# One quad first at the start of a four-layer graph stack

**Profile.** One profiled execution on the slowest core, in us unless ns is written; L12 is line 12 of the kernel. 1 busy time (PEld: TensorE's weight loads), 2 busy tenths in 40 slices (PEclk: granted clock), 3 DMA queues, 4 the chain that ended last, 5 costly groups with the idle time before them and its releaser, 6 DMA issues.

```text
span 773.1 us, 12576 instructions
## 1 busy us (share of the span) xinstructions
PE 703.1 (91%) x4198; PEld 591.3 (76%) x4198; DVE 600.1 (78%) x1461; ACT 521.4 (67%) x1083; POOL 298.9 (39%) x423
## 2 busy tenths in 40 slices
PE   3899799989999988989999989989999988989897
PEld 2678588778888767878788767878878867868665
DVE  4698997888978967888977976788986787876343
ACT  5566677578777757767877867667777657657544
POOL 4212424563334343463344332574333232542420
PEclk9999999999999999999999999999999999999999
DMA  6520011100000020400000020210000000110001
GB/s 154 136 59 1 2 45 20 49 2 4 5 4 1 1 58 12 126 28 3 6 3 1 1 58 1 69 42 4 7 3 1 1 0 1 55 55 7 7 1 55
DMA packets 47623, 21.08 MB, mean 27 GB/s; under 512 B 9032, under 2 KB 47560, under 8 KB 47560
## 3 DMA queue, kind: packets, MB, share of 16 engines
q1 hardware_dynamic: 47560, 20.29, 9.8%
HBM read 15.27 MB, written 4.19 MB: 25 GB/s over the span
## 4 chain that ended last, share of the span: by engine, by line
PE 42%; DVE 30%; ACT 12%; POOL 9%; issue 5%; DMA 1%; DVEq 0%; SPq 0%; POOLq 0%; ACTq 0%
PE bank L405 7%; PE bank L407 7%; PE bank L406 7%; PE bank L400 5%; DVE zd L1327 4%; DVE hd L1339 4%; DVE h L1331 4%; POOL rstd L938 3%; DVE bank L1353 3%; DVE rh L1350 3%; ACT bank L910 2%; ACT xn L713 2%; PE bank L613 2%; DVE h_hi L1334 2%; ACT g_hi L893 2%
## 5 line engine op out<-in xcount | busy, mean ns | idle before, releaser
L954 POOL TENSOR_TENSOR h_lo<-h,h_hi 128x512 fp32r<-128x512 f32 x64 | 81.8, 1279 | 334.2 <-DVE h_hi L1334 334.2
L405 PE MATMUL bank<-h_hi,whh_hi 128*128 128x512 f32 x240 | 107.8, 449 | 13.4 <-DVE rh L1350 12.6
L1350 DVE SCALAR_TENSOR_TENSOR rh<-bank,rh 128x512 f32<-128x512 f32 x80 | 54.9, 687 | 66.9 <-ACT bank L904 66.8
L405 PE MATMUL bank<-g_hi,wc_hi 128*128 128x512 f32 x240 | 103.6, 432 | 0.7 <-DVE h L1331 0.3
L407 PE MATMUL bank<-h_lo,whh_hi 128*128 128x512 f32 x240 | 96.8, 403 | 0.0
L406 PE MATMUL bank<-h_hi,whh_lo 128*128 128x512 f32 x240 | 96.6, 403 | 0.0
L406 PE MATMUL bank<-g_hi,wc_lo 128*128 128x512 f32 x240 | 94.8, 395 | 0.0
L407 PE MATMUL bank<-g_lo,wc_hi 128*128 128x512 f32 x240 | 94.7, 395 | 0.0
L400 PEld LDWEIGHTS bank<-edge,hn 128*128 128x128 f32 x640 | 84.5, 193 | 10.3 <-DVE edge L1053 3.1
L713 ACT ACTIVATE xn<-x_res,shift,rstd 128x128 f32<-128x128 f32 x128 | 55.8, 486 | 50.2 <-POOL shift L940 50.0
L400 PE MATMUL bank<-edge,hn 128*128 128x128 f32 x640 | 85.3, 276 | 2.9 <-DVE edge L1053 2.9
(11 more groups left out here) (169 smaller groups left out, 1631.6 us busy)
## 6 DMA issues: line engine op xcount, KB each, us to landing
x_in<-in_x SPq DMA_DIRECT2D x8, 512.0 KB, 5.5
adj_in<-in_adj SPq DMA_DIRECT2D x8, 512.0 KB, 4.9
x_res<-in_x SPq DMA_DIRECT2D x16, 256.0 KB, 2.8
out_x<-x_res SPq DMA_DIRECT2D x16, 256.0 KB, 2.3
xz<-x_res SPq DMA_DIRECT2D x16, 50.0 KB
w_sb<-in_L_gnn_W SPq DMA_DIRECT2D x1, 640.0 KB, 5.6
w_sb<-in_L_gnn_W SPq DMA_DIRECT2D x5, 128.0 KB, 5.6
rows<-in_adj SPq DMA_DIRECT2D x32, 0.6 KB
```

The source lines that it names most:

```text
L405: nc.tensor.matmul(dst[:], w_hi, m_hi, start=start, stop=False)
L954: nc.gpsimd.tensor_tensor(h_lo[q][:], h[q][:], h_hi[q][:].bitcast(f32), ALU.subtract).then_inc(sem["h_lo_new"], 1)
L1350: nc.vector.scalar_tensor_tensor(rh[:], R_BANK[:], 1.0, rh[:], ALU.add, ALU.mult).then_inc(sem["rh_ready"], 1)
```

**Starting point.**

| what | value |
| --- | --- |
| time, median of 3 runs | 774.82 us (773.11 to 776.09) |
| profiled execution, its own time | 774.86 us |
| profiled execution, its span | 773.1 us |
| TensorE (PE) busy | 703.1 us, 91% of the span |
| VectorE (DVE) busy | 600.1 us, 78% |
| ScalarE (ACT) busy | 521.4 us, 67% |
| GpSimd (POOL) busy | 298.9 us, 39% |
| mean granted TensorE clock | 0.989 |
| chain that ended last, by engine | PE 42%, DVE 30%, ACT 12%, POOL 9%, issue 5%, DMA 1% |

**Computes.**

```python
h = jnp.maximum(_layernorm(x, axis=-1), 0.0)
x = x + _L0_gnn_ref(h, adj, nodemask, L0_gnn_weight, L0_gnn_w_ih, L0_gnn_w_hh, L0_gnn_b_ih, L0_gnn_b_hh)
...
A = (adj != 0).astype(x.dtype)
h = x
for l in range(weight.shape[0]):                 # 5 layers
    m = jnp.einsum('bnd,de->bne', h, weight[l])
    agg = jnp.einsum('bij,bid->bjd', A, m)
    h = _gru_cell(agg, h, w_ih, w_hh, b_ih, b_hh)
return h * mask[..., None]
```

**Change tried.** The loads come in another order and other sizes: quad 0 of `x` (one transfer of a quad), the weights of the folds and of the state products, quad 1, two biases, the adjacency of quad 0, three small weights, then quads 2 and 3 and the rest of the adjacency. Ahead of the loop, quad 0 alone gets its norm, its turn, its halves and its edges, together with fold 0; quad 1 gets its norm and turn and quad 2 its norm. The norm of quad 3, and turns, halves and edges of the quads 1 to 3, are put into slots 0 to 4, and the folds 1 to 4 move from the slots 1 to 4 to the slots 4 to 7. Ten of the weights' turns wait for three transfers in place of eight; three others follow after the first aggregation. The diff, cut:

```diff
@@ -278,17 +279,27 @@
...
-            load_x(0)
+            def load_first(dst, src, graphs, loaded):
+                sp.dma_start(dst[:, graphs], src[graphs].rearrange("b n d -> n b d")).then_inc(sem[loaded], 16)
...
+            load_first(x_in, x, cols(0), "x_first")
+            w = sem["fold_weights_loaded"]
+            sp.dma_start(wih_nat[:], w_ih.rearrange("(g c) e -> c g e", g=3)).then_inc(w, 16)
+            sp.dma_start(conv_nat[:], conv_w.rearrange("l d e -> d l e")).then_inc(w, 16)
+            sp.dma_start(whh_nat[:], w_hh.rearrange("(g c) e -> c g e", g=3)).then_inc(w, 16)
+            load_first(x_in, x, cols(1), "x_second")
...
-            sp.dma_start(conv_nat[:], conv_w.rearrange("l d e -> d l e")).then_inc(w, 16)
-            sp.dma_start(wih_nat[:], w_ih.rearrange("(g c) e -> c g e", g=3)).then_inc(w, 16)
-            sp.dma_start(whh_nat[:], w_hh.rearrange("(g c) e -> c g e", g=3)).then_inc(w, 16)
+            sp.dma_start(bih[:], b_ih.rearrange("(g c) -> c g", g=3)).then_inc(w, 16)
+            sp.dma_start(bhh[:], b_hh.rearrange("(g c) -> c g", g=3)).then_inc(w, 16)
+            load_first(adj_in, adj, cols(0), "adj_first")
...
-            sp.dma_start(bih[:], b_ih.rearrange("(g c) -> c g", g=3)).then_inc(w, 16)
-            sp.dma_start(bhh[:], b_hh.rearrange("(g c) -> c g", g=3)).then_inc(w, 16)
...
-            load_adjacency(0)
+            for q in (2, 3):
+                load_first(x_in, x, cols(q), "x_loaded")
+            load_first(adj_in, adj, cols(1), "adj_loaded")
+            load_first(adj_in, adj, slice(HALF, RG), "adj_loaded")
...
@@ -415,24 +428,23 @@
...
-            pe.wait_ge(sem["weights_loaded"], 16 * N_EARLY)
+            pe.wait_ge(sem["fold_weights_loaded"], 16 * N_FOLD)
...
-            for i in range(3):
-                nc.tensor.transpose(bank[3][:, i * 128:(i + 1) * 128], whh_nat[:, i, :], ident[:])
...
-            nc.tensor.transpose(bank[5][:, 0:128], conv_nat[:, 4, :], ident[:])
-            nc.tensor.transpose(bank[5][:, 128:256], w3_nat[:], ident[:])
-            nc.tensor.transpose(bank[5][:, 256:256 + B], mask_nat[:], ident[0:B, 0:B]).then_inc(sem["w_turned"], 1)
-            for q in range(QUADS):
-                turn_first_norm(0, q)
+            for i in range(3):
+                last = nc.tensor.transpose(bank[3][:, i * 128:(i + 1) * 128], whh_nat[:, i, :], ident[:])
+            last.then_inc(sem["w_turned"], 1)
+            turn_first_norm(0, 0)
...
             def fold(l):
...
-                elif l < 3:
+                elif l == 1:
+                    pe.wait_ge(sem["hx_ready"], 3)
+                elif l == 2:
...
@@ -440,6 +452,12 @@
...
+            def turn_other_weights():
+                pe.wait_ge(sem["weights_loaded"], 16 * N_EARLY)
+                nc.tensor.transpose(bank[5][:, 0:128], conv_nat[:, 4, :], ident[:])
+                nc.tensor.transpose(bank[5][:, 128:256], w3_nat[:], ident[:])
+                nc.tensor.transpose(bank[5][:, 256:256 + B], mask_nat[:], ident[0:B, 0:B]).then_inc(sem["w_turned"], 1)
...
             def keep_busy(r, products):
...
@@ -615,8 +633,10 @@
...
             def beside(slot):
-                if 1 <= slot < LAYERS:
-                    fold(slot)
+                if slot in (1, 3):
+                    turn_first_norm(0, 2 + slot // 2)
+                if FOLD_FROM <= slot < FOLD_FROM + LAYERS - 1:
+                    fold(slot - FOLD_FROM + 1)
...
@@ -664,7 +684,9 @@
...
             turn_h(0)
+            turn_first_norm(0, 1)
...
+            turn_other_weights()
             for n in range(ALL):
...
@@ -693,6 +715,8 @@
...
+                else:
+                    pe.wait_ge(sem["w_turned_read"], 2)
...
@@ -734,16 +758,13 @@
...
-            for q in range(QUADS):
-                norm_relu(0, 0, q, x_in, x_in)
-            for q in range(QUADS):
-                first_h(0, q)
+            norm_relu(0, 0, 0, x_in, x_in)
+            first_h(0, 0)
+            norm_relu(0, 0, 1, x_in, x_in)
...
             def folded_hi(l):
...
-            folded_hi(0)
...
             def l1_read_turned(r, q):
...
@@ -838,8 +859,12 @@
...
             def beside(slot):
-                if 1 <= slot < LAYERS:
-                    folded_hi(slot)
+                if slot in (1, 3):
+                    first_h(0, 2 + slot // 2)
+                if slot == 0:
+                    norm_relu(0, 0, 3, x_in, x_in)
+                if FOLD_FROM <= slot < FOLD_FROM + LAYERS - 1:
+                    folded_hi(slot - FOLD_FROM + 1)
...
@@ -893,7 +918,10 @@
...
+            folded_hi(0)
+            first_h(0, 1)
             aggregate_hi(0)
+            norm_relu(0, 0, 2, x_in, x_in)
             for n in range(ALL):
...
@@ -994,6 +1022,10 @@
...
             def beside(slot):
+                if slot == 0:
+                    power(0, 0, 3)
+                if slot in (0, 2, 4):
+                    first_low_half(0, slot // 2 + 1)
...
@@ -1018,10 +1050,10 @@
...
-            for q in range(QUADS):
-                power(0, 0, q)
-            for q in range(QUADS):
-                first_low_half(0, q)
+            power(0, 0, 0)
+            power(0, 0, 1)
+            first_low_half(0, 0)
+            power(0, 0, 2)
...
@@ -1046,7 +1078,9 @@
...
             def edges(r, q):
-                if q == 0:
+                if r == 0 and q == 0:
+                    dve.wait_ge(sem["adj_first"], 16)
+                elif q == 0 or (r == 0 and q == 1):
...
@@ -1119,30 +1153,26 @@
...
-            dve.wait_ge(sem["x_loaded"], 32)
-            for q in range(QUADS):
-                graph_stats(0, q, x_in)
-                mean_variance(0, 0, q)
-            dve.wait_ge(sem["weights_loaded"], 16 * N_EARLY)
-            dve.wait_ge(sem["consts"], 1)
-            nc.vector.tensor_tensor(brz2[:], bih[:, 0:2], bhh[:, 0:2], ALU.add).then_inc(sem["dve_turns"], 1)
-            dve.wait_ge(sem["dve_turns"], 1)
-            nc.vector.tensor_scalar(brz[:], brz2[:], 0.5, None, ALU.mult)
+            dve.wait_ge(sem["x_first"], 16)
+            graph_stats(0, 0, x_in)
+            mean_variance(0, 0, 0)
+            dve.wait_ge(sem["x_second"], 16)
+            graph_stats(0, 1, x_in)
+            mean_variance(0, 0, 1)
             dve.wait_ge(sem["w_turned"], 1)
             nc.vector.tensor_copy(wihT[:], bank[2][:, 0:384].rearrange("e (g c) -> e g c", g=3))
+            nc.vector.tensor_copy(convT[:, 0:4, :], quad(bank[4])).then_inc(sem["w_turned_read"], 1)
...
-            nc.vector.tensor_copy(convT[:, 0:4, :], quad(bank[4]))
-            nc.vector.tensor_copy(convT[:, 4, :], bank[5][:, 0:128])
-            nc.vector.tensor_copy(w3T[:], bank[5][:, 128:256])
-            nc.vector.tensor_copy(mask_all[:], bank[5][:, 256:256 + B])
+            dve.wait_ge(sem["dve_turns"], 1)
+            nc.vector.tensor_tensor(whh_lo[:], bank[3][:, 0:384].rearrange("e (g c) -> e g c", g=3),
+                                    whh_hi[:].bitcast(f32), ALU.subtract)
+            split_first(0, 0)
+            edges(0, 0)
+            dve.wait_ge(sem["weights_loaded"], 16 * N_EARLY)
+            nc.vector.tensor_tensor(brz2[:], bih[:, 0:2], bhh[:, 0:2], ALU.add).then_inc(sem["dve_turns"], 1)
...
-            nc.vector.tensor_tensor(whh_lo[:], bank[3][:, 0:384].rearrange("e (g c) -> e g c", g=3),
-                                    whh_hi[:].bitcast(f32), ALU.subtract).then_inc(sem["w_turned_read"], 1)
...
+            nc.vector.tensor_scalar(brz[:], brz2[:], 0.5, None, ALU.mult)
...
-            for q in range(QUADS):
-                split_first(0, q)
-            edges(0, 0)
...
             def folded_lo(l):
...
@@ -1150,6 +1180,13 @@
...
+            dve.wait_ge(sem["w_turned"], 2)
+            nc.vector.tensor_copy(convT[:, 4, :], bank[5][:, 0:128])
+            nc.vector.tensor_copy(w3T[:], bank[5][:, 128:256])
+            nc.vector.tensor_copy(mask_all[:], bank[5][:, 256:256 + B]).then_inc(sem["w_turned_read"], 1)
+            dve.wait_ge(sem["x_loaded"], 32)
+            graph_stats(0, 2, x_in)
+            mean_variance(0, 0, 2)
...
             def shares():
...
@@ -1267,9 +1304,14 @@
...
             def beside(slot):
...
+                    split_first(0, slot // 2 + 1)
+                if slot == 0:
+                    graph_stats(0, 3, x_in)
+                    mean_variance(0, 0, 3)
+                if slot in (0, 2, 4):
...
-                if 1 <= slot < LAYERS:
-                    folded_lo(slot)
+                if FOLD_FROM <= slot < FOLD_FROM + LAYERS - 1:
+                    folded_lo(slot - FOLD_FROM + 1)
...
```

More of the change, by code:

```diff
@@ L147, in graph_stack @@
         sem = {n: ctx.enter_context(nc.semaphore(n)) for n in (
-            "weights_loaded", "late_weights_loaded", "x_loaded", "adj_loaded", "rows_loaded",
+            "fold_weights_loaded", "weights_loaded", "late_weights_loaded", "x_first", "x_second", "x_loaded", "adj_first", "adj_loaded", "rows_loaded",
             "pe_passed", "dve_passed",
@@ L236, in graph_stack @@
```

(5 more changed lines are left out.)

**Effect.** New time over old: 0.9971, so close to no change.

| kernel | median | executions | ratio to before, 95% interval |
| --- | --- | --- | --- |
| before | 774.81 us | 20, 772.81 to 777.70 | |
| changed | 772.66 us | 20, 770.40 to 774.31 | 0.9971 (0.9960 to 0.9981) |

The change makes the kernel 2.15 us faster, 0.3%. The 20 executions of the changed kernel are ten from 770.40 to 772.28 us and ten from 773.04 to 774.31 us, so its median lies in a gap between two groups. The profiled execution of the changed kernel took 770.40 us, the shortest of its 20, and that of before 774.86 us, close to its median: the two traces differ by 4.46 us, more than the medians do.

The account below looks back on a forecast made before the run. At the start a serial chain of loads, powers, norms, casts and edges, not TensorE, was taken as the bound. 8.0 - 1.5 - 0.5 - 0.5 = 5.5 us gained, 774.8 to 769.3 us, range 766.5 to 772.5.

Parts of the forecast that it names:

- the cost of ScalarE's order in the first step: In step 0 ScalarE stands behind quad 3's norm, waiting for its statistics and power; first tanh and state product about 1.5 us late.
- the lead is carried to the end unchanged: After the start, the remaining 77 steps should keep the 5.5 us gain, since they wait for no transfer of the start.
- The shorter chain ahead of the first state product: Before the loop, quad 0 alone on the serial chain brings the first state product from 24.19 to near 16.2 us, 8.0 earlier.
- Folds and turns beside the first steps: Work moved beside the first steps costs about 0.5 us for turns and low halves and about 0.5 more for folds.
- The half of it for the turns and low halves of the later quads: Two quad turns on TensorE and late low halves on GpSimd cost about 0.5 us.
- The half for the folds: Folds beside the group masks in slots 4 to 7 cost about 0.5 us more.
- The way to the other side: First four steps each wait about 2.5 us; 10 us lost against 8 gained gives 777 us; no chance of its own.

**Why the prediction was wrong.**

It forecast 769.3 us, a gain of 5.5, with a range of 766.5 to 772.5 us. The kernel takes 772.66 us, a gain of 2.15 us (ratio 0.9971, 0.9960 to 0.9981). The sign was right, the size was not: the step that failed first is the cost of ScalarE's order in the first step, which left out the norm of quad 2, and the second is that the lead is carried to the end unchanged.

- **The shorter chain ahead of the first state product (state times `w_hh` on TensorE): right, and even larger.** It was put at 8.0 us (24.2 to 16.2 us); the trace shows 14.92 us, 9.3 us less. One quad of x landed by 3.65 us and the first weight turn (a transposition on TensorE) began at 6.86 in place of 10.56 us. What the sum did not name: 1.9 us of the old start was TensorE's clock and no work. It fell to a granted clock of 0.51 (24 to 26 us), the lower level of 1.2 GHz, behind 2.9 us without a matmul; with that time filled by dummy products the clock stayed up, and the stretch from the first aggregation to the next turn took 2.99 in place of 4.85 us. 1.2 us of the difference stand ahead of the first state product, so they were in the 24.2 us that the forecast read off, and 0.7 behind it, where they add to the lead without a term in the sum. In the changed kernel TensorE's longest idle time behind its first matmul, up to the first new state, was 1.5 us, and the granted clock stayed at 1.00.
- **What ScalarE's order costs in the first step: right mechanism, less than half the size. This is the largest missed term.** The prediction took 1.5 us for the norm of quad 3 in front of the first tanh, and nothing for the norm of quad 2. It was 3.3 us in both profiled executions, because the norm of quad 2 stands in front as well, at the end of the work ahead of the loop: ScalarE waits for its inputs until 19.03 us, then makes `rh` (the state product with its bias) at 20.59, then the norm of quad 3, and the first tanh is at 23.17 us. The norm of quad 3 is 1.54 us of the chain of waits, as forecast, but as its own work: ScalarE did not wait for its statistics or its power, which were there by 21.05 us, ahead of its start at 21.63. The wait was that for quad 2. With both norms left out the tanh came at 19.23 us, the first new state was 9.3 us ahead of before (5.95 in the changed kernel), and the kernel took 768.8 us. With both norms kept, but one moved into the first step and one behind that step's last tanh, the kernel took 768.88 us (ratio to before 0.9934, 0.9909 to 0.9958), and the fifth new state came 1.96 us earlier than in the changed kernel. The Trainium skill's page "PSUM — Partial Sum Buffer", section "Engine vs sequencer instructions", calls ScalarE's queue strictly first in, first out; by that rule whatever is put in front of a tanh delays it with its wait as well as its work, and these traces agree: `rh` starts at 16.12 us without the norm of quad 2 in front of it and at 20.59 us behind it.
- **Folds and turns beside the first steps: 1.0 us forecast, 1.8 measured.** The half of it for the turns and low halves of the later quads cost almost nothing (the lead was 5.95 us at the first new state and 5.89 at the third). The half for the folds (products of the weights, each 0.65 us on the chain) was 1.7 us: two folds a step stand on a TensorE without a gap in the steps of the third and fourth state, and a low half stands on VectorE's chain ahead of the group masks: the lead fell from 5.9 us at the third new state to 4.2 at the fifth. With three of the folds moved to later slots it was 5.7 us at the fifth, and 4.7 from the seventh on, as the steps that took them were full too.
- **"The remaining 77 steps carry it to the end unchanged": this step failed.** The first profiled execution did carry 4.2 us to 4.4 at the last state, but it is the shortest of 20. A second one, 772.17 us and close to the median, had the same start and lost 1.5 us at the 36th state, where TensorE had been idle at 290 to 292 us and then had a granted clock of 0.79, 0.50 and 0.86 in three windows of 2 us; turns of 0.44 us took 0.85. The kernels' executions spread over 4 to 5 us with these falls (770.4 to 774.3 changed, 772.8 to 777.7 before), and the sum went by one execution of before that had a fall at its start and no costly one later. The Trainium skill's page "TensorE: Matmul & The Clock Gate", section "What's actually happening", says that the number of matmuls at the slow clock varies between runs of one kernel with the phase of the hardware's monitor. The two traces of one kernel agree in that slow stretches stood at different places, at 276 to 282 us for nothing in one and at 292 to 298 us for 1.5 us in the other; no run here shows the monitor.
- **The way to the other side** was a loss of 2.5 us in each of the first four steps, as each waits for a half, a norm or an edge made just before it, 777 us. The loss was 5.1 us up to the fifth state in all, and mostly in one step.

The main cause of the measured outcome: the chain ahead of the loop is 9.3 us shorter, and ScalarE's queue, with two norms in front of the first tanh, gives 3.3 of it back at once (with both left out, the lead at the first new state was 9.27 in place of 5.95 us and the median 3.6 us lower). The crowded steps of the third to the fifth state take 1.8 more. Of the 4.2 us that are left there, 1.9 come from the slow clock in the old start and not from the order of the work: an estimate is 2.3 us (4.18 - 1.86) had the clock stayed up in both. Between the 4.0 us that are left at the fifth state in the near-median execution and the 2.15 us of the medians, 1.3 us is the fall of the clock that was seen (2.7 us ahead at the last state); how often such a fall meets either kernel, and so the last half microsecond, stays open.

**What to carry to other kernels.**

When work is moved from a prologue into the first steps, write out for each engine what its queue then holds in front of the next link of the chain, with the waits of that work and not only its durations; an item put one place later, behind the link, can cost almost nothing (here 0.04 of 2.00 us). A serial prologue can hold idle time of TensorE and behind it a slow clock, so that part of its length is not work (here 1.9 us in two executions of two). And where a gain is of the size of the scatter between executions, compare medians, and use a single pair of traces only to find the place of a loss.

**What the runs showed of the hardware.**

- A fall of the clock that costs depends on where it lands: the same 9.82 us from the 33rd to the 34th state with and without a granted clock of 0.50 in it, and 1.5 us more at the 36th.
- Eight fp32 products of 128x384 appear as 16 rows in the trace and took 5.16 us, 0.32 us each row. The kernel's own fp32 fold has two rows too, 0.65 us in the chain.
- The edges of one quad take 0.42 us on VectorE at 11.72 us, where they began ahead of GpSimd's low half (11.88), and 1.27 to 1.52 us where they began during it (the prediction read 1.48 us off the old chain and left 0.8 us for the edges in the new one). The Trainium skill's page "SBUF — State Buffer", section "Who interferes with whom", has VectorE's two-port modes and GpSimd exclude each other for a whole instruction, and the one that issues first has the ports; the two durations agree with that. A sum of two biases of 128x2 began at 12.06 us beside a low half of 1.38 us and took 1.23 us; in the kernel before it took 0.13.
